# Local attention taken half by half: the next half's projection laid between the present half's tiles, on one Trainium2 core

## Chip, cores and metric

The kernel runs on 1 core of one Trainium2 chip. The metric is the device time of one execution in microseconds; the time of the kernel before is the median of 3 runs.

## The reference, cut to what matters

The whole reference is a two-layer model on 4 sequences of 1024 tokens with 128 features (4096 tokens). The change touches the attention of its last block, which runs twice (two layers, each followed by a feed-forward):

```python
def local_attention(q, k, v):                       # 8 heads of 64, WINDOW = 64
    bq = q.reshape(b, h, w, WINDOW, d) * QK_SCALE
    ...
    bk, bv = (look_around(bk), look_around(bv))     # each window and the one before it
    sim = jnp.einsum('bhwid,bhwjd->bhwij', bq, bk)
    mask = (i < j) | (i > j + WINDOW) | (j == -1)
    attn = jax.nn.softmax(jnp.where(mask, -big, sim), axis=-1)
    return jnp.einsum('bhwij,bhwjd->bhwid', attn, bv)

def _layer(x, wqkv, qs, ksc, wo, ...):
    h = shift_token(x)                              # half of the features one token later
    q, k, v = jnp.split(h @ wqkv, 3, axis=-1)
    q = l2norm(q) * qs
    k = l2norm(k) * ksc
    q, k = rotary_xpos(q, k)
    x = x + local_attention(q, k, v) @ wo
    ...
```

## The kernel before

The program is a row of stages, each with an instruction stream per engine written out by hand; waits are semaphore counts. No scheduler reorders anything: each engine does its instructions in the order of its stream. The stage of the change is `local_attention` (called twice). The features lie on the 128 partitions and the tokens along the free axis.

A batch is a sequence of 1024 tokens; it has two halves of 512 tokens. For each batch the stage does two phases, one after the other:

- **Projection**, 16 units `u`. A unit is 128 features (two heads) of q or of k for one half. `project` (L1532) makes two products `a` = 0 and 1 of 128x512, the plain one and the one with each head's two halves exchanged, which the rotary step needs; each is three fp32r matmuls (`product`, L94: high and low parts). ACT squares the plain product (`square`, L1710), DVE multiplies both by the tables out of PSUM (`rotate`, L1816), POOL adds the two (`add`, L1933) into `q`, or into `tsum` for k. PE sums the squares over a head (`squares_k`, L1555; `squares_q`, L1564), ACT makes inverse norms (L1717, L1722; for q L1730, L1734), DVE scales k (`scale`, L1830). q's norms are turned by PE (`turn_norms`, L1572) and left in `rnq` (L1838).
- **Scoring**, 16 steps `H`. A step is a tile of 128 tokens and four of the eight heads. PE makes the scores (`scores`, L1602), DVE adds the mask and takes the maximum (`maximum`, L1848) and makes the bias (L1857), ACT takes four exponentials with their sums (L1750), DVE inverts the sums (`inverse_sum`, L1865), POOL divides the probabilities in two parts (`divide`, L1938), PE transposes them (`turn`, L1620), DVE copies them to SBUF (`evacuate`, L1874), PE multiplies by the values (`values`, L1638), and after every second step ACT writes the tile's output (`leave_out`, L1757).

At the batch's end PE multiplies by the output weights (`output`, L1648) and DVE adds into `y` (`leave_output`, L1880); the next batch's value products (`value_product`, L94) lie between the two outputs. The eight PSUM banks serve both phases: units go by turns to banks 0 and 2 or 1 and 3, scores to 0 and 1 or 2 and 3, transposes to 4 or 5, outputs to 6 or 7. The scratch of the one phase also lies in buffers of the other (`turned`, `tsum` in `oT`; `ms` in `sqk`; `pr` in `sqq`). What orders the phases on PE is plain loops:

```python
for n in range(NU):                       # L1658
    if n + 1 < NU:
        project(NU * b + n + 1)
    ...
for H in range(h0, h0 + NH2):             # L1672
    if H + 2 < h0 + NH2:
        scores(H + 2)
    turn(H)
    if H > h0:
        values(H - 1)
```

Of the kernel before, what the change touches and what calls it, by code (L numbers as in the profile page):

```python
# [1432 lines left out]
def local_attention(nc, tag, W, loads, loaded, tables_loaded, y, tables, dc, ident, masks, norm_bias, ln_bias):  # L1433
# [7 lines left out]
    NU = 16  # L1441
    NI = L // QT
    NK = NU // 2
    NH2 = 2 * NI
    RP = 3
    blocks, zsel, sel8 = dc[:, 0:P], dc[:, P:P + 32], dc[:, P + 32:P + 40]
    with PhaseMemory(nc, tag) as m:
# [4 lines left out]
        oT = m.sb("oT", [P, 4, L])  # L1452
        sh_hi = m.sb("sh_hi", [P, 2, TILE])
        sh_lo = m.sb("sh_lo", [P, 2, TILE])
        sqk = m.sb("sqk", [P, 2, TILE])
# [3 lines left out]
        qn = m.sb("qn", [P, 2, TILE])  # L1459
        rnq = m.sb("rnq", [P, NI, HF])  # L1460
# [5 lines left out]
        turned = oT[:, 0:2, :].rearrange("q e (a n) -> q e a n", a=2)  # L1466
        tsum = oT[:, 2:4, :].rearrange("q e (a n) -> q (e a) n", a=2)
        ms = sqk[:, :, :].rearrange("q e (c n) -> q e c n", n=QT)
        pr = sqq[:, 0:RP, :].rearrange("q e (c n) -> q e c n", n=QT)
        prT = qn  # L1470
        bank = [m.ps(f"bank{n}", [P, 512]) for n in range(8)]
# [4 lines left out]
        pq_done = m.sem("pq_done")  # L1476
# [22 lines left out]
        ev_done = [m.sem(f"ev_done{n}") for n in range(2)]  # L1499
# [5 lines left out]
        def unit(u):  # L1505

            n = u % NU
            return n // 8, n % 2, n % 8 // 2

        def slot(H):  # L1510

            return H // 2 % NI, H % 2

        with nc.Block() as block:
            @block.sync
            def _(sp):
                for dst, src in loads:
                    sp.dma_start(dst, src).then_inc(loaded, 16)
                for b in range(NB):
                    for j in range(2):  # L1520
                        t0, t1 = 4 * j, min(4 * j + 4, NI - 1)
                        sp.wait_ge(v_done, NI * b + 4 * j + 4)
                        if b > 0:
                            sp.wait_ge(av_done, NH2 * (b - 1) + 2 * min(4 * j + 5, NI))
                        if b == 0 and j == 0:
                            sp.wait_ge(init, 2)
                        sp.dma_start(v_mid[WIN:P, t0:t0 + 4, :], v[0:WIN, t0:t0 + 4, :]).then_inc(mid_in[j], 16)
                        sp.dma_start(v_mid[0:WIN, t0 + 1:t1 + 1, :], v[WIN:P, t0:t1, :]).then_inc(mid_in[j], 16)

            @block.tensor  # L1530
            def _(pe):
                def project(u):  # L1532
                    b, n = divmod(u, NU)
                    j, z, r = unit(u)
                    if n < 2 and b > 0:
                        pe.wait_ge(y_done, 2 * (b - 1) + n + 1)
                    if n >= 2:
                        pe.wait_ge(sq_done, u - 1)
                        pe.wait_ge(turned_done, u - 1)
                    if n % 8 == 0:  # L1540
                        pe.wait_ge(parts_done, 2 * b + j + 1)
                    for a in range(2):
                        last = product(nc, bank[2 * a + n % 2][:, :], [w[:, 2 * z + a, r * P:(r + 1) * P] for w in W["qk"]],
                                       (sh_hi[:, j, :], sh_lo[:, j, :]), True, True)
                    last.then_inc(pq_done, 1)

                def squares_k(u):
                    b = u // NU
                    ku = u // 2
                    pe.wait_ge(sq_done, u + 1)  # L1550
                    if ku % NK >= 2:
                        pe.wait_ge(ln_done, ku - 1)
                    else:
                        pe.wait_ge(v_done, NI * (b + 1) - 1 + ku % NK)
                    nc.tensor.matmul(bank[4 + ku % 2][:, :], blocks, sqk[:, ku % 2, :], start=True, stop=True).then_inc(kss_mm, 1)  # L1555

                def squares_q(b, j):
                    pe.wait_ge(sq_done, NU * b + 8 * j + 7)
                    if j == 0 and b > 0:
                        pe.wait_ge(oc_done, NI * b)  # L1560
                    if j == 1:
                        pe.wait_ge(lnq_done, 2 * b + 1)
                    for r in range(4):
                        last = nc.tensor.matmul(bank[6][32 * r:32 * r + 32, :], zsel, sqq[:, r, :], start=True, stop=True)  # L1564
                    last.then_inc(qn_mm, 1)

                def turn_norms(b, j):
                    pe.wait_ge(rnT_done, 2 * b + j + 1)
                    if j == 1:
                        pe.wait_ge(rnq_done, 2 * b + 1)  # L1570
                    for i in range(4):
                        last = nc.tensor.matmul(bank[7][:, i * HF:(i + 1) * HF], qn[:, 1, i * QT:(i + 1) * QT], sel8,  # L1572
# [3 lines left out]
                def value_product(b, t):  # L1576
                    if b > 0 and t < 2:
                        pe.wait_ge(ev_done[t], NI * b)
                    if t >= 2:
                        pe.wait_ge(v_done, NI * b + t - 1)  # L1580
                    pe.wait_ge(parts_done, 2 * b + t // 4 + 1)
                    product(nc, bank[4 + t % 2][:, :], [x[:, t // 4, t % 4 * P:(t % 4 + 1) * P] for x in (sh_hi, sh_lo)],
                            W["v"], True, True).then_inc(v_mm, 1)

                def scores(H):
                    b = H // NH2
                    i, hf = slot(H)
                    if hf == 0 and i % 4 == 0:
                        pe.wait_ge(sum_done, NU * b + 2 * i + 7)
                        pe.wait_ge(k_done, NK * b + i + 4)  # L1590
                    if H % NH2 >= 2:
                        pe.wait_ge(max_done, 4 * H - 4)
                    else:
                        pe.wait_ge(sq_done, NU * b + NU)
                        pe.wait_ge(turned_done, NU * b + NU)
                    for rr in range(2):
                        r = 2 * hf + rr
                        for z in range(2):
                            rows = slice(z * WIN, (z + 1) * WIN)
                            for e in range(2):  # L1600
                                c0 = i * QT + e * WIN
                                last = nc.tensor.matmul(bank[2 * hf + z][e * WIN:(e + 1) * WIN, rr * KW:(rr + 1) * KW],  # L1602
# [3 lines left out]
                def turn(H):  # L1606
                    b = H // NH2
                    i, hf = slot(H)
                    if H % NH2 >= 2:
                        pe.wait_ge(ev_done[hf], H // 2)  # L1610
                    else:
                        pe.wait_ge(ln_done, NK * (b + 1))
                    for p in range(2):
                        pe.wait_ge(pn_done, 2 * H + p + 1)
                        for c in (2 * p, 2 * p + 1):
                            last = turn_block(bank[4 + hf], c, pr[:, H % RP, c, :])
                    last.then_inc(t_done, 1)

                def turn_block(to, c, block):
                    return nc.tensor.transpose(to[:, c * QT:(c + 1) * QT], block, ident)  # L1620

                def values(H):
                    g, b = H // 2, H // NH2
                    i, hf = slot(H)
                    pe.wait_ge(ev_done[hf], g + 1)
                    if hf == 0:
                        if i >= 2:
                            pe.wait_ge(oc_done, g - 1)
                        else:
                            pe.wait_ge(rnq_done, 2 * b + 2)  # L1630
                        if i % 4 == 0:
                            pe.wait_ge(mid_in[i // 4], 32 * (b + 1))
# [935 lines left out]
```

## Time and profile before

| what | us |
|---|---|
| median of 3 runs | 2282.08 (2274.61 to 2282.09) |
| the profiled execution, its own time | 2274.97 |
| its span in the profile | 2273.2 |
| first attention, first to last instruction | 1362.9 to 1729.2 |
| second attention | 1813.0 to 2179.2 |

The profile shows PE busy for 88% of the span, DVE 75%, ACT 57%, POOL 43%; the mean granted clock of TensorE is 0.951 of full speed. A busy PE counts matmuls whose ends overlap, so the shares are read beside the starts of instructions in the timeline. The chain of waits that ended last lies in the final feed-forward and does not reach the attention, so the attention is read from its own windows.

### The profile page before, as it was taken

The numbers are of one execution on the slowest core, as the hardware profiler recorded it, in microseconds if no ns is written. First come the engines' busy times: TensorE is split into PE (matmuls) and PEld (weight loads), VectorE is DVE, ScalarE is ACT, GpSimd is POOL, SyncE is SP. The second block draws the span as 40 slices with busy tenths as digits, with TensorE's granted clock in tenths as the row PEclk, the third lists the DMA queues.
The fourth block names the chain that finished last, engine by engine and source line by source line (L and its number), as shares of the span: only waits on it lengthen the run. The fifth ranks groups of instructions, "written<-read, shape, count | busy, mean of one in ns | idle before, by whom it ended". The sixth has DMA issues, their size and how long they took to land. (4 is left out here: it accounts for less than half of the span.)

```text
span 2273.2 us, 41657 instructions
## 1 busy us (share of the span) xinstructions
PE 1990.6 (88%) x14076; PEld 1253.0 (55%) x14076; DVE 1699.2 (75%) x4337; ACT 1303.7 (57%) x2668; POOL 978.7 (43%) x879
## 2 busy tenths in 40 slices
PE   6968988877999998859999968989898789899886
PEld 3313333345777776437777726655565566556644
DVE  3659999947888887658888846686676866866766
ACT  5954444434666665315444536685776566857765
POOL 0359999930000000534444424454353454544534
PEclk9979999988999999869999989999999999999999
DMA  1023232212121110361220011101100011011000
GB/s 65 7 75 138 84 128 94 74 75 77 38 75 38 38 38 38 127 196 43 57 57 27 12 70 45 36 2 36 29 9 29 10 36 36 2 36 36 2 1 37
DMA packets 44529, 116.70 MB, mean 51 GB/s; under 512 B 5416, under 2 KB 14400, under 8 KB 41856
## 3 DMA queue, kind: packets, MB, share of 16 engines
q1 hardware_dynamic: 44320, 114.06, 16.5%
q8 instruction: 113, 1.85, 0.3%
q14 instruction: 96, 0.79, 0.1%
HBM read 82.71 MB, written 16.12 MB: 43 GB/s over the span
## 5 line engine op out<-in xcount | busy, mean ns | idle before, releaser
L552 DVE TENSOR_TENSOR_SCAN ms_st<-ms_ring,ms_inp 128x1024 f32<-128x1024 f32 x128 | 286.1, 2277 | 3.3 <-ACT ms_ring L508 1.1
L593 PE MATMUL ms_p_y<-ms_st,k_consts 128*128 128x512 f32 x512 | 251.2, 614 | 33.0 <-DVE ms_st L552 32.6
L1750 ACT ACTIVATE at_sqq<-at_sqk,at_nb,at_rnq 128x128 f32<-128x128 f32 x512 | 245.8, 482 | 16.9 <-DVE at_nb L1857 14.6
L830 ACT ACTIVATE mo_hid<-mo_p_up,b_gw 128x512 f32<-128x512 f32 x256 | 169.3, 691 | 131.6 <-PE mo_p_up L94 130.9
L1816 DVE SCALAR_TENSOR_TENSOR at_oT<-at_bank,d_dv,d_tables 128x512 f32<-128x512 f32 x256 | 180.7, 747 | 83.0 <-ACT at_sqq L1710 43.2
L508 ACT ACTIVATE ms_ring<-a_delta 128x1024 f32<-128x1024 f32 x128 | 131.5, 1028 | 170.0 <-DVE ms_st L552 170.0
L1938 POOL TENSOR_TENSOR at_sqq<-at_sqq,at_rs 128x256 f32<-128x256 f32 x256 | 162.2, 648 | 152.6 <-DVE at_rs L1865 150.6
L1311 ACT ACTIVATE ba_pT<-ba_p_t 128x512 f32<-128x512 f32 x240 | 133.0, 595 | 162.6 <-PE ba_p_t L1195 160.6
L1162 POOL TENSOR_SCALAR_AFFINE_SELECT ba_pT<-ba_pT 128x512 f32<-128x512 f32 x224 | 138.3, 634 | 169.5 <-ACT ba_pT L1311 168.2
L593 PEld LDWEIGHTS ms_p_y<-ms_st,k_consts 128*128 128x128 f32 x512 | 88.3, 189 | 194.0 <-DVE ms_st L552 124.0
L87 DVE TENSOR_TENSOR mo_hid_lo<-mo_hid,mo_hid_hi 128x512 fp32r<-128x512 f32 x256 | 173.5, 691 | 15.1 <-ACT mo_hid_hi L834 9.7
L1933 POOL TENSOR_TENSOR at_q<-at_oT 128x512 f32<-128x512 f32 x64 | 101.7, 1589 | 186.8 <-DVE at_oT L1816 185.8
L1329 DVE CUSTOM_DVE_ANT_0 ba_dump<-ba_p_s,c_cm,ba_gmin 128x256 f32<-128x256 f32 x384 | 162.4, 478 | 22.0 <-PE ba_p_s L1177 20.6
L2334 POOL MEMSET c_kst<- 128x1024 f32 x8 | 7.3, 950 | 391.6 <-POOLq L2357 391.6
L523 POOL TENSOR_TENSOR ms_inp<-a_w,a_h 128x1024 f32<-128x1024 f32 x64 | 149.1, 2376 | 10.3 <-DVE ms_st L552 9.5
L523 POOL TENSOR_TENSOR ms_inp<-a_w,ms_B_rest 128x1024 f32<-128x1024 f32 x64 | 149.0, 2374 | 1.4 <-DVE ms_st L552 1.4
L1620 PE MATMUL at_bank<-k_consts,at_sqq 128*128 128x128 f32 x512 | 112.6, 315 | 39.6 <-POOL at_sqq L1938 35.7
L94 PE MATMUL at_bank<-at_sh_hi,d_qk_w_hi 128*128 128x512 f32 x256 | 125.0, 488 | 17.2 <-DVE at_oT L1816 17.2
L1177 PE MATMUL ba_p_s<-c_kst,c_qx 128*128 128x256 f32 (+1 forms) x512 | 120.0, 323 | 13.3 <-DVE ba_mask_r L82 7.9
L1848 DVE CUSTOM_DVE_ANT_0 at_sqk<-at_bank,d_masks 128x128 f32<-128x128 f32 x512 | 117.9, 286 | 12.3 <-PE at_bank L1602 10.7
L1177 PEld LDWEIGHTS ba_p_s<-c_kst,c_qx 128*128 128x128 f32 x512 | 86.8, 199 | 50.5 <-DVE ba_nmx L1329 23.0
L94 PE MATMUL mo_p_up<-mo_h_hi,b_w_hi 128*128 128x512 f32 x256 | 102.6, 401 | 5.5 <-DVE mo_h_lo L87 5.5
(262 smaller groups left out, 5172.3 us busy)
## 6 DMA issues: line engine op xcount, KB each, us to landing
a_h<-B_scratch SPq DMA_DIRECT2D x32, 512.0 KB
ms_B_rest<-B_scratch SPq DMA_DIRECT2D x32, 512.0 KB, 4.2
mo_wb<-w_scratch SPq DMA_DIRECT2D x8, 2048.0 KB
at_v_mid<-at_v SPq DMA_DIRECT2D x24, 512.0 KB, 4.4
qk_scratch<-c_hi SPq DMA_DIRECT2D x32, 256.0 KB, 4.7
c_kst<-qk_scratch SPq DMA_DIRECT2D x16, 416.0 KB
c_qx<-qk_scratch SPq DMA_DIRECT2D x64, 104.0 KB
bw_w_full<-in_W SPq DMA_DIRECT2D x2, 2048.0 KB
```

Source lines behind the costliest of these rows:

```text
L87: return engine.tensor_tensor(lo.bitcast(F32R), full, hi, ALU.subtract)
L94: last = nc.tensor.matmul(out, w[i].bitcast(F32R), x[j].bitcast(F32R), start=start and n == 0, stop=stop and n == 2)
L523: nc.gpsimd.tensor_tensor(inp[:, at % NI, :], w[:, c, b * L:(b + 1) * L], row(n), ALU.mult).then_inc(inp_done, 1)
L552: nc.vector.tensor_tensor_scan(st[:, at % NT, :], ring[at % ND][:, :], inp[:, at % NI, :], 0.0, ALU.mult, ALU.add).then_inc(st_done, 1)
L593: last = nc.tensor.matmul(p_y[:, c, a, :], ident, st[:, at % NT, a * TILE:(a + 1) * TILE], start=False, stop=n == NS - 1)
L830: nc.scalar.activation(hid[:, i, :], p_up[:, i, :], ACT.Gelu_apprx_tanh, bias=bias).then_inc(gelu_done, 1)
L1162: nc.gpsimd.affine_select(out=pT[:, n % RP, :, :], in_=pT[:, n % RP, :, :], pattern=[[0, 4], [side, QT]], compare_op=ALU.is_ge, fill=0.0, ...
L1177: last = nc.tensor.matmul(p_s[:, e, G % 2 * W2:G % 2 * W2 + k1 - k0], qx[:, slot, 4 * G + s, c0:c0 + QT].bitcast(F32R), kst[:, g // NI8 % ...
L1329: nc.vector.tensor_tensor_reduce(dump[:, u % 2, 0:width], p_s[:, G // 2, G % 2 * W2:G % 2 * W2 + width], mask_s[:, 1 if g % NI8 == 1 else ...
L1750: nc.scalar.activation(pr[:, H % RP, c, :], ms[:, H % 2, c, :], ACT.Exp, bias=nb[:, H % 2, c:c + 1], scale=rnq[:, i, 4 * hf + c:4 * hf + c ...
L1816: last = nc.vector.scalar_tensor_tensor(out=turned[:, u % 2, a, :], in0=bank[2 * a + u % 2][:, :], scalar=W["scales"][:, 2 * z + a:2 * z + ...
L1938: nc.gpsimd.tensor_tensor(part, part, rs[:, H % 2, 2 * p:2 * p + 2].unsqueeze(2).to_broadcast([P, 2, QT]), ALU.mult).then_inc(pn_done, 1)
```

## The change

The unit of work becomes a half (512 tokens, `s` = 0 to 7, 8 units and 8 steps each). All engines now walk one list of slots `g` = -11 to 67: slot `g` (with `s, h = divmod(g, 8)`) holds step `g` of the scoring and unit `u = g + 11` of the projection (`LEAD` = 11), which belongs to the next half, or to the one after for the last three slots of a half. The units come in the order q0 k0 q1 k1 q2 q3 k2 k3 (`UNITS`). The rest of a half's work has fixed slots: value products, sums of squares, norms, the output of the half before (its first two matmuls at the end of slot 2, the other two in slot 3) and its addition to `y` (end of slot 3).

On PE a unit's product `a` = 1 stands before the step's transposes and `a` = 0 after them; each of the two has a semaphore of its own (`pq_done[a]`). The buffers shared by the phases are parted, `oT` holds one half, `tsum` 2 buffers. Each PSUM bank now has one purpose, so units, scores, transposes and outputs each have a single buffer (units 0 to 7 also use the score banks by turns). The arithmetic, the kinds of instruction and their number are the same: 128 units, 128 steps.

```diff
-        turned = oT[:, 0:2, :].rearrange("q e (a n) -> q e a n", a=2)
...
-        bank = [m.ps(f"bank{n}", [P, 512]) for n in range(8)]
+        p_unit = [m.ps(f"p_unit{a}", [P, 512]) for a in range(2)]
+        p_score = [m.ps(f"p_score{z}", [P, 512]) for z in range(2)]
+        p_turn = m.ps("p_turn", [P, 512])
+        p_out = m.ps("p_out", [P, 512])
+        p_k = m.ps("p_k", [P, 512])
+        p_v = m.ps("p_v", [P, 512])
...
+        def slots():
+
+            for g in range(-LEAD, NS2 * NH2 + 4):
+                yield g, g // NH2, g % NH2
...
+                def project(u, a):
+                    s, n = divmod(u, NU)
+                    z, r = UNITS[n]
+                    done = u - 1 if u <= NU else u
+                    if u >= 2:
+                        pe.wait_ge(turned_done, 2 * done - a)
+                        if a == 0:
+                            pe.wait_ge(sq_done, done)
...
+                def squares_k(s, n):
+                    ku = 4 * s + n
+                    pe.wait_ge(sq_done, NU * s + K_UNITS[n] + 1)
+                    if n == 2 and s >= 2:
+                        pe.wait_ge(y_done, s - 1)
...
                 pe.wait_ge(tables_loaded, 48)
-                for b in range(NB):
...
+                for g, s, h in slots():
+                    if is_score(g + 2):
+                        scores(g + 2)
+                    if h == 3 and is_half(s - 1):
+                        output(s - 1, 1)
+                    if h == 7 and is_half(s + 2):
+                        squares_k(s + 2, 0)
+                    if h in (1, 4, 5) and is_half(s + 1):
+                        squares_k(s + 1, (1, 4, 5).index(h) + 1)
+                    if is_unit(g + LEAD):
+                        project(g + LEAD, 1)
+                    if is_score(g):
+                        turn(g)
+                    if is_unit(g + LEAD):
+                        project(g + LEAD, 0)
+                    if is_score(g - 1):
+                        values(g - 1)
+                    if h == 2 and is_half(s - 1):
+                        output(s - 1, 0)
+                    if h == 3 and is_half(s + 1):
+                        squares_q(s + 1)
+                    if h == 5 and is_half(s + 1):
+                        turn_norms(s + 1)
+                    if h == 6 and is_half(s + 2):
+                        value_product(s + 2, 0)
+                    if h in (0, 1, 4) and is_half(s + 1):
+                        value_product(s + 1, (0, 1, 4).index(h) + 1)
...
+                for g, s, h in slots():
+                    for c in (0, 1):
+                        if is_score(g + 1):
+                            exponential(g + 1, c)
...
+                    for c in (2, 3):
+                        if is_score(g + 1):
+                            exponential(g + 1, c)
+                    if is_unit(g + LEAD):
+                        square(g + LEAD)
...
+                for g, s, h in slots():
+                    if is_score(g + 2):
                         for c in range(4):
-                            maximum(H, c)
...
+                            maximum(g + 2, c)
+                    if h == 6 and is_half(s + 1):
+                        leave_norms(s + 1)
+                    if is_score(g + 2):
+                        bias(g + 2)
+                    if h == 0 and is_half(s + 1):
+                        scale(s + 1, 0)
+                    if h in (2, 5, 6) and is_half(s + 1):
+                        scale(s + 1, (2, 5, 6).index(h) + 1)
+                    if is_unit(g + LEAD):
+                        rotate(g + LEAD)
+                    if is_score(g + 1):
+                        inverse_sum(g + 1, 0)
+                        inverse_sum(g + 1, 1)
+                    if is_score(g):
+                        evacuate(g)
+                    if h == 3 and is_half(s - 1):
+                        leave_output(s - 1)
+                    if h == 0 and 0 <= s < NS2 - 2:
+                        split_upper(s + 2)
+                    if h == 1 and 0 <= s < NS2 - 2:
+                        split_lower(s + 2)
...
+                for g, s, h in slots():
+                    if is_unit(g + LEAD):
+                        add(g + LEAD)
+                    if is_score(g + 1):
+                        divide(g + 1, 0)
+                        divide(g + 1, 1)
```

PE before, at the change from projection to scoring of the first batch (the last unit's plain and exchanged products in banks 1 and 3, sums of squares, two steps' scores, a step's transposes):

```order
L94 MATMUL at0_bank1<-at0_sh_hi,d_qk_w_lo 128x512
L94 MATMUL at0_bank3<-at0_sh_hi,d_qk_w_hi 128x512
L94 MATMUL at0_bank3<-at0_sh_lo,d_qk_w_hi 128x512
L94 MATMUL at0_bank3<-at0_sh_hi,d_qk_w_lo 128x512
L1555 MATMUL at0_bank5<-at0_sqk,d_dc 128x512
L1564 MATMUL at0_bank6<-at0_sqq,d_dc 32x512 x4
L1602 MATMUL at0_bank0<-at0_k,at0_q 64x128 x2
```

PE in the change, slot 2 of the second half (product 1 in `p_unit1`, transposes L1629, product 0 in `p_unit0`, values L1646, first part of the output L1657, scores L1619):

```order
L94 MATMUL at0_p_unit1<-at0_sh_hi,d_qk_w_hi 128x512
L94 MATMUL at0_p_unit1<-at0_sh_lo,d_qk_w_hi 128x512
L94 MATMUL at0_p_unit1<-at0_sh_hi,d_qk_w_lo 128x512
L1629 MATMUL at0_p_turn<-k_consts,at0_pr 128x128 x4
L94 MATMUL at0_p_unit0<-at0_sh_hi,d_qk_w_hi 128x512
L94 MATMUL at0_p_unit0<-at0_sh_lo,d_qk_w_hi 128x512
L94 MATMUL at0_p_unit0<-at0_sh_hi,d_qk_w_lo 128x512
L1646 MATMUL at0_p_out<-at0_prT,at0_v_mid 64x64 x2
```

A step's transposes now stand between the two products of a unit, where before all of a batch's products stood ahead of all its transposes.

POOL before, at the end of the first batch's additions (L1933) and its divisions (L1938):

```order
L1933 TENSOR_TENSOR at0_oT<-at0_oT 128x512
L1933 TENSOR_TENSOR at0_q<-at0_oT 128x512
L1933 TENSOR_TENSOR at0_oT<-at0_oT 128x512
L1938 TENSOR_TENSOR at0_sqq<-at0_sqq,at0_rs 128x256 x32
L1933 TENSOR_TENSOR at0_q<-at0_oT 128x512
```

POOL in the change, inside the first half (L1908 is the addition, L1913 the division):

```order
L1908 TENSOR_TENSOR at0_tsum<-at0_turned 128x512
L1913 TENSOR_TENSOR at0_pr<-at0_pr,at0_rs 128x256 x2
L1908 TENSOR_TENSOR at0_q<-at0_turned 128x512
L1913 TENSOR_TENSOR at0_pr<-at0_pr,at0_rs 128x256 x2
L1908 TENSOR_TENSOR at0_q<-at0_turned 128x512
```

The run of 32 divisions is broken up: each slot has one addition, and the two divisions of the next step stand behind it.

## Rows read from the trace of the kernel before

**Rows 1.** Windows: the first attention stage, then pieces of it.
```profile
core 0: us, PE busy (x) PEld busy (x) DVE busy (x) ACT busy (x) POOL busy (x), PEclk, DMA share, GB/s
1362.90:1730.00 367.10, 327.30 (x3040) 215.86 (x3040) 252.45 (x968) 250.98 (x721) 173.76 (x194) 0.96 0.10 24
...
1372.70:1409.00 36.30, 33.39 (x142) 22.14 (x144) 26.69 (x40) 21.09 (x36) 22.94 (x16) 1.00 0.21 48
1409.00:1450.00 41.00, 34.40 (x570) 23.77 (x568) 33.35 (x199) 36.89 (x138) 20.73 (x32) 0.96 0.01 3
1498.00:1505.00 7.00, 4.75 (x68) 2.83 (x60) 5.55 (x33) 6.28 (x19) 2.13 (x4) 0.87 0.01 2
1505.00:1515.00 10.00, 9.83 (x145) 7.12 (x144) 7.62 (x49) 8.75 (x36) 4.66 (x8) 0.75 0.01 3
```

**Rows 2.** Waits in the first attention: engine line waited for, us, times, longest.
```profile
POOL at_q L1933 <- DVE at_oT L1816: 92.9, 24, 18.0
POOL at_sqq L1938 <- DVE at_rs L1865: 75.7, 72, 4.0
```

**Rows 3.** Timeline, scoring: start us, us, engine line operation xcount [idle before <-releaser].
```profile
1424.30 0.35 DVE L1865 RECIPROCAL at_rs<-at_den 128x2 f32<-128x2 f32 x2
...
1424.55 1.18 POOL L1938 TENSOR_TENSOR at_sqq<-at_sqq,at_rs 128x256 f32<-128x256 f32 x2 [1.11 <-DVE at_rs L1865]
1424.57 0.69 DVE L1874 COPY at_qn<-at_bank 128x512 f32<-128x512 f32 x1
...
1425.78 0.20 PEld L1620 LDWEIGHTS at_bank<-k_consts,at_sqq 128*128 128x128 f32 x2 [0.31 <-POOL at_sqq L1938]
...
1426.15 0.20 PEld L1638 LDWEIGHTS at_bank<-at_qn,at_v_mid 128*64 128x64 f32 x4 [0.17 <-issue]
...
1426.77 0.42 PEld L1602 LDWEIGHTS at_bank<-at_k,at_q 64*64 64x64 f32 x16
...
1427.36 0.20 PEld L1620 LDWEIGHTS at_bank<-k_consts,at_sqq 128*128 128x128 f32 x2 [0.17 <-issue]
...
1429.01 1.45 POOL L1938 TENSOR_TENSOR at_sqq<-at_sqq,at_rs 128x256 f32<-128x256 f32 x2 [1.20 <-DVE at_rs L1865]
...
1429.58 0.42 DVE L82 CAST at_sh_hi<-d_y 128x512 fp32r<-128x512 f32 x1
```

**Rows 4.** Timeline, projection.
```profile
1376.15 0.19 PEld L94 LDWEIGHTS at_bank<-at_sh_hi,d_qk_w_hi 128*128 128x128 f32 x1 [0.69 <-issue]
...
1376.72 0.40 PE L94 MATMUL at_bank<-at_sh_hi,d_qk_w_lo 128*128 128x512 f32 x1
...
1376.96 0.39 PE L94 MATMUL at_bank<-at_sh_hi,d_qk_w_hi 128*128 128x512 f32 x1
...
1377.85 1.41 DVE L1816 SCALAR_TENSOR_TENSOR at_oT<-at_bank,d_dv,d_tables 128x512 f32<-128x512 f32 x2 [0.50 <-PE at_bank L94]
...
1379.34 1.29 POOL L1933 TENSOR_TENSOR at_q<-at_oT 128x512 f32<-128x512 f32 x1 [0.63 <-DVE at_oT L1816]
...
1381.93 0.58 ACT L1710 ACTIVATE at_sqq<-at_bank 128x512 f32<-128x512 f32 x1
...
1382.55 0.75 DVE L1816 SCALAR_TENSOR_TENSOR at_oT<-at_bank,d_dv,d_tables 128x512 f32<-128x512 f32 x1 [0.30 <-ACT at_sqq L1710]
```

**Rows 5.** The additions' line (L1933): durations ns min/median/max, first and last start.
```profile
L1933 POOL TENSOR_TENSOR at_q<-at_oT x32: 1287/1674/1744, 1376.2 to 1676.3; 128x512 f32<-128x512 f32 x32
L1933 POOL TENSOR_TENSOR at_oT<-at_oT x32: 1269/1286/1291, 1377.4 to 1678.5; 128x512 f32<-128x512 f32 x32
```

**Rows 6.** Timeline, end of the first attention.
```profile
1720.62 7.13 PE L1648 MATMUL at_bank<-at_oT,d_wo_w 128*128 128x512 f32 x16
...
1727.79 1.39 DVE L1880 TENSOR_TENSOR d_y<-at_bank,d_y 64x512 f32<-64x512 f32 x2 [2.04 <-PE at_bank L1648]
```

**Rows 7.** A group of the first attention, 8 calls: xcount | busy us, mean ns.
```profile
L1564 PE MATMUL at_bank<-at_sqq,d_dc 128*32 128x512 f32 x64 | 8.5, 605 | 0.0
```

**Rows 8.** DMA issues of the page: KB each, median us from issue to landing.
```profile
at_v_mid<-at_v SPq DMA_DIRECT2D x24, 512.0 KB, 4.4
```

More of the change, by code:

```diff
@@ L1531, in _ @@
             def _(pe):
[L1532 to L1562, printed above, removed]
+                def project(u, a):
[6 more added lines that the diff above has]
+                            pe.wait_ge(sq_done, done)
+                    if n == 0:
+                        pe.wait_ge(parts_done, s + 1)
+                    product(nc, unit_banks(u)[a][:, :], [w[:, 2 * z + a, r * P:(r + 1) * P] for w in W["qk"]],
+                            (sh_hi[:, s % 2, :], sh_lo[:, s % 2, :]), True, True).then_inc(pq_done[a], 1)
@@ L1641, in values @@
                                     start=True, stop=True)
                     last.then_inc(av_done, 1)
-                def output(b, j):
-                    pe.wait_ge(oc_done, NI * b + 4 * j + 4)
-                    pe.wait_ge(max_done, 4 * NH2 * (b + 1))
-                    for r in range(4):
-                        last = nc.tensor.matmul(bank[j][:, :], W["wo"][:, r, :], oT[:, r, j * TILE:(j + 1) * TILE],
-                                                start=r == 0, stop=r == 3)
-                    last.then_inc(wo_mm, 1)
@@ new lines, in output @@
+                def output(s, part):
+                    if part == 0:
+                        pe.wait_ge(oc_done, NT * s + 4)
+                        pe.wait_ge(ln_done, min(4 * (s + 2) + 2, 4 * NS2))
+                    for r in (2 * part, 2 * part + 1):
+                        last = nc.tensor.matmul(p_k[:, :], W["wo"][:, r, :], oT[:, r, :], start=r == 0, stop=r == 3)
+                    if part == 1:
+                        last.then_inc(wo_mm, 1)
+                pe.wait_ge(tables_loaded, 48)
@@ L1878, in leave_output @@
+                def leave_output(s):
+                    dve.wait_ge(wo_mm, s + 1)
                     for half in (0, 1):
[L1879 to L1880 removed]
+                        yt = token_shifted(y, s, half)
+                        last = nc.vector.tensor_tensor(yt, p_k[half * 64:half * 64 + 64, :], yt, ALU.add)
                     last.then_inc(y_done, 1)
[L1883 to L1885 removed]
+                for s in range(2):
+                    split_upper(s)
+                    split_lower(s)
```

413 lines of the change are left out of this document (158 added, 255 removed).

## The prediction

> **What bounds the kernel now.** I read the page first (the span, the engines' shares, the chain that ended last), then the windows of the two attention stages, then the waits, and last the timeline of single slots. The chain that ended last lies wholly in the last feed-forward, so it says nothing of this stage. The stage has two regimes [rows 1]: in a batch's projection PE is busy 33.39 of 36.30 us and ACT 21.09; in its scoring ACT is busy 36.89 of 41.00 and PE 34.40. Over the first stage PE has 327.30 us of work, DVE 252.45, ACT 250.98, POOL 173.76. POOL stands idle most: 92.9 us before additions and 75.7 us before divisions [rows 2]. The stage runs from 1362.9 to the end of the last addition into y, 1727.79 + 1.39 = 1729.2 [rows 6]: 366.3 us, or 45.8 for each of 8 halves. PE's work alone is 327.30 / 8 = 40.9 per half, so overlap of the two regimes could win at most some 5 us per half, less what it costs to fill and empty the pipeline. That is the room.
>
> **What the change puts in its place: a ring through all engines.** Nothing is added or removed in work (128 units, 128 steps); all is order. Per half DVE has 31.6 us, ACT 31.4 and POOL 21.7 (each window sum over 8) [rows 1], so no engine but PE is near a bound by throughput. But the new order closes a loop that did not exist. In a slot PE makes the transposes of step g and only then product 0 of unit u. ACT squares that product, DVE rotates it, POOL adds it; only behind this addition on POOL stand the two divisions of step g+1; and the transposes of step g+1 wait for them. So one slot can't be shorter than once round. Let D be the end of the second division:
>
> - PE takes up the last two transposes .05 later (POOL 1424.55 + 1.18 = 1425.73, load at 1425.78) and its next load comes at 1426.15 [rows 3]: .42.
> - Three matmuls of product 0, from the first load at 1376.15 to the end of the third, 1376.72 + .40 [rows 4]: .97.
> - ACT's square .60 (the one at 1381.93 took .58) [rows 4], with .03 to start: .63.
> - DVE's second rotation: .75, beginning 1382.55 where ACT ended 1382.51 [rows 4]: .79.
> - POOL: start .08 after DVE (1377.85 + 1.41 = 1379.26, then 1379.34) and 1.29 [rows 4], 1.286 the median of the k additions [rows 5]: 1.37.
> - Two divisions: 1.18 [rows 3].
>
> Sum 5.36 us per slot, 42.9 per half, already more than PE's 40.9 and all but 3 of the 45.8 of today.
>
> **What lies on top of the ring.** First, POOL loses time while DVE runs an operation wholly in SBUF: the addition beside `scale` has a median of 1.674 against 1.286 for the k additions [rows 5], and a pair of divisions beside the first part of the split takes 1.45 against 1.18 [rows 3]. In the change both parts of the split fall behind `evacuate`, beside the addition: .27 and .39. The four `scale` begin when the divisions are nearly over; their cost lies between nothing and .39, and I take .15, the nearer end being nothing: .6. Together 1.26 per half.
>
> Second, PE has slack in a slot, but not for everything put there. After product 0 (three matmuls, 1376.96 less 1376.15 = .81 to the next load [rows 4]) come values .62 and the scores .59 (starts 1426.15, 1426.77, 1427.36 [rows 3]) and product 1, .70: at about D + 3.1 PE is ready, and the last transposes start at D + 5.4. With .25 for the first two transposes, some 2 us are free. Value products (three matmuls, .70), `squares_k` (two passes of .43, .86), `squares_q` (8.5 / 8, 1.06 [rows 7]) and `turn_norms`, taken alike, come to 1.9 at most between two steps' transposes, and fit. The output does not: 16 passes take 7.13 less a last overlap [rows 6], so .43 a pass and 3.44 for the 8 of a half, and both parts lie between the transposes of slot 2 and of slot 3. PE then gets to the last transposes at D + 3.14 + 3.44 + .25 = 6.83 instead of 5.41: **1.4 more**.
>
> Third, the added wait: `squares_k` at slot 4 shares its bank with the output and so waits for `leave_output`, which stands last in slot 3 on DVE: after the rotation (D + 2.81), the inverse sums .35 and the copy .69 [rows 3], then 1.39 [rows 6], about D + 5.3. Behind that wait PE holds `squares_k` .86, product 1 .70 and the transposes .25, so the last transposes start at 7.15 instead of 5.4: **1.75 more**. In both stretched slots everything else (ACT's next exponentials, DVE's maxima) has time.
>
> The DMAs that copy v to `v_mid` keep their order on SP's queue; a half's last values leave ACT in slot 5, and the next half's first product with them comes some 4 slots, over 20 us, later, against 4.4 us to landing [rows 8]: no cost.
>
> A full half is then 42.9 + 1.26 + 1.4 + 1.75 = **47.3 us**, the first half (no output before it) 44.1.
>
> **The sum for one attention.** The pipeline fills: 1.5 us to the first matmul, 11 units at today's 36.30 / 16 = 2.27 [rows 1], five value products 3.5, two steps' scores 1.2, the stretch at the lower clock 1.0 (an estimate), and from the last unit's square to the first division pair 3.97: 36.2 to D of step 0. Then 53 slots carry a unit: 44.1 + 5 x 47.3 + 5 slots of the seventh half (5 x 5.36, two `scale`, both stalls: 30.3) = 310.9. Ten slots with steps alone at today's scoring pace of 41.00 / 16 = 2.56 at most; without the edges of that window I take 2.35: 23.5, and 3 (an estimate from the output's 3.44) for the output that falls among them. After the last division: transposes .4, copy .7, values .6, output copy .6, output 3.4, addition 1.4 and some .7 of hand-overs: 7.8. Together 36.2 + 310.9 + 23.5 + 3 + 7.8 = 381.4, against 366.3: **15.1 slower per attention, 30.2 for the two**. On the profiled execution's own 2274.97 (1.7 beyond its span) that is 2305.2. That execution lies 7.1 below the median and near the lowest run; I put the forecast half that gap higher, at **2309 us**. This is the likeliest case, 0.60, and by itself goes from 2279 to 2332: below, the two stalls at half (3.15 / 2 in 6 halves, 9 per attention) and `scale` at nothing (.6 in 6.6 halves, 4); above, `scale` at .39 each (6 per attention) and additions .1 longer (5).
>
> **The rivals.**
>
> *The extras vanish (0.20).* The ring stands, but PE finds the output's and the wait's time elsewhere, and POOL is not held up: 53 x 5.36 = 284, and with the same ends 355: 12 less than today per attention, 2274.97 - 24 = 2251, faster than before. For it: ring times are sums of isolated waits, and POOL's starts are rough. Against: each stall is an order written out on PE, with no other instruction to put before it. It decides if a full half is under (366.3 - 70.5) x 8 / 53 = 44.6, that is, if less than 1.8 of the 4.4 us of extras is real.
>
> *PE becomes the bound (0.08).* If the ring does not hold, a slot costs PE's 40.9 / 8: 53 x 5.11 = 271, 341 with the ends, 2225. The Trainium skill (Perfetto Trace Analysis, Optimization Strategy) holds that where the most contended engine changes from regime to regime, interleaving the regimes may help. The windows show just such a change of engine, and by that rule alone this rival's time would be the forecast. Against it: the additions and divisions are one queue in program order.
>
> *All additions are slow (0.07).* If the copy and the maxima also hold POOL up, as `scale` does, each slot has an addition of 1.67: .39 x 53 = 20 more per attention, about 2350.
>
> *The clock falls (0.05).* Before, in 1498 to 1505 PE was busy 4.75 of 7 us, and the next 10 us were granted .75 of full speed, between the levels 1.2 and 2.4 GHz [rows 1]. In the change PE waits some 2 us in most slots. PE's work at full clock is about 40.9 x .96 = 39.3 per half, so a mean grant under 39.3 / 47.3 = .83 would make PE the bound; at .75 a half takes 52.4, 5.1 more, 34 per attention, 2377. For the present: the scoring of before has waits too, at .96. The Trainium skill (TensorE: Matmul & The Clock Gate, A second HAM failure mode) speaks against the change here: a kernel whose PE paused briefly as it went round its PSUM banks was seen to fall to the lower clock again and again. By that rule this rival would be the forecast; the scoring windows agree with it only at the batch's boundary.
>
> **How the numbers follow.** Changes under 0.5% can't be told from none here. Of the forecast's 0.60, about 0.13 lies within 0.5% of before. Faster by more: 0.20 + 0.08 = 0.28. The same: 0.13. Slower: 0.47 + 0.07 + 0.05 = 0.59. The range leaves out PE as the bound and the fallen clock, and reaches from just under the vanished extras to the slow additions: 2240 to 2352.
>
> **What would show it.** Right: in the middle of a stage the divisions (L1913) recur every 5.3 to 5.5 us in slots 5 to 8, with the addition (L1908) directly before them and POOL idle until DVE's rotation; PE waits for POOL before its transposes (L1629); in slot 3 PE reaches them late behind the output (L1657); in slot 4 PE stands before `squares_k` (L1573) until DVE's `leave_output`; a half is about 47 us. Wrong: PE without waits and halves of 41 us; additions at 1.67 in all slots; a granted clock under .83; or a slot clearly under 5.2, which would mean that the ring is not closed as I read it.

## The result and the profile after

The changed kernel takes 2315.01 us (median of 4 runs, 2311.13 to 2316.03) against 2281.57 of the kernel before beside it (4 runs): ratio 1.0157, interval 1.0142 to 1.0172, slower by 33 us. The profiled execution takes 2311.13 with a span of 2309.4, 36.2 over the span before. The two attentions hold 34.7 of that. The first runs from the first cast to the end of the last addition into `y`, 1743.15 + 1.39 - 1360.59 = 384.0 us against 366.3, the second from 1830.76 to 2212.62 + 1.39, 383.3 against 366.2:

```profile
1360.59 0.55 DVE L82 CAST at_sh_hi<-d_y 128x512 fp32r<-128x512 f32 x1 [0.79 <-PEq L51]
...
1743.15 1.39 DVE L1860 TENSOR_TENSOR d_y<-at_p_k,d_y 64x512 f32<-64x512 f32 x2 [5.17 <-PE at_p_k L1657]
...
1830.76 0.55 DVE L82 CAST at_sh_hi<-d_y 128x512 fp32r<-128x512 f32 x1 [0.87 <-PEq L51]
...
2212.62 1.39 DVE L1860 TENSOR_TENSOR d_y<-at_p_k,d_y 64x512 f32<-64x512 f32 x2 [5.17 <-PE at_p_k L1657]
```

The windows of the changed kernel, first the stage, then pieces of it (to set beside [rows 1]):

```profile
core 0: us, PE busy (x) PEld busy (x) DVE busy (x) ACT busy (x) POOL busy (x), PEclk, DMA share, GB/s
1360.50:1745.00 384.50, 333.11 (x3040) 208.84 (x3040) 262.53 (x968) 247.76 (x721) 168.24 (x194) 0.96 0.10 23
...
1450.00:1498.00 48.00, 42.27 (x402) 25.93 (x400) 34.51 (x126) 32.39 (x95) 22.19 (x25) 1.00 0.10 24
...
1442.50:1446.00 3.50, 3.50 (x36) 2.48 (x35) 2.39 (x5) 2.81 (x8) 1.87 (x2) 0.51 0.00 0
1446.00:1450.00 4.00, 4.00 (x38) 2.75 (x31) 2.08 (x11) 1.69 (x6) 0.73 (x2) 1.00 0.00 0
```

No engine's work grew much (PE 333.11 us against 327.30) and none is full in the half 1450 to 1498. The engines wait for each other in turn. The waits of the first attention, against [rows 2]: POOL's waits for the inverse sums fall from 75.7 us to 16.2, and it now waits for the rotations before nearly every addition; PE waits for the divisions and for the addition into `y`.

```profile
POOL at_tsum L1908 <- DVE at_turned L1799: 101.8, 31, 4.5
POOL at_q L1908 <- DVE at_turned L1799: 89.7, 32, 5.0
...
PE at_p_turn L1629 <- POOL at_pr L1913: 30.8, 36, 2.5
...
POOL at_pr L1913 <- DVE at_rs L1848: 16.2, 12, 3.7
...
PE at_p_k L1573 <- DVE d_y L1860: 8.7, 6, 1.4
```

POOL's queue over one half, additions and pairs of divisions (idle time before them in brackets; some additions left out). The spacing between the ends of two pairs is the length of a slot:

```profile
1445.35 1.38 POOL L1913 TENSOR_TENSOR at_pr<-at_pr,at_rs 128x256 f32<-128x256 f32 x2
...
1451.85 1.64 POOL L1913 TENSOR_TENSOR at_pr<-at_pr,at_rs 128x256 f32<-128x256 f32 x2
...
1457.48 1.19 POOL L1913 TENSOR_TENSOR at_pr<-at_pr,at_rs 128x256 f32<-128x256 f32 x2
1463.11 1.27 POOL L1908 TENSOR_TENSOR at_tsum<-at_turned 128x512 f32<-128x512 f32 x1 [4.45 <-DVE at_turned L1799]
1464.34 1.18 POOL L1913 TENSOR_TENSOR at_pr<-at_pr,at_rs 128x256 f32<-128x256 f32 x2
1469.69 1.27 POOL L1908 TENSOR_TENSOR at_tsum<-at_turned 128x512 f32<-128x512 f32 x1 [4.17 <-DVE at_turned L1799]
1470.91 1.71 POOL L1913 TENSOR_TENSOR at_pr<-at_pr,at_rs 128x256 f32<-128x256 f32 x2
...
1476.64 1.19 POOL L1913 TENSOR_TENSOR at_pr<-at_pr,at_rs 128x256 f32<-128x256 f32 x2
1480.60 1.28 POOL L1908 TENSOR_TENSOR at_tsum<-at_turned 128x512 f32<-128x512 f32 x1 [2.77 <-DVE at_turned L1799]
1481.84 1.19 POOL L1913 TENSOR_TENSOR at_pr<-at_pr,at_rs 128x256 f32<-128x256 f32 x2
...
1487.02 1.71 POOL L1913 TENSOR_TENSOR at_pr<-at_pr,at_rs 128x256 f32<-128x256 f32 x2
...
1492.71 1.38 POOL L1913 TENSOR_TENSOR at_pr<-at_pr,at_rs 128x256 f32<-128x256 f32 x2
```

The ends lie 6.76, 5.18, 6.85, 7.10, 5.21, 5.20, 5.70 and 5.36 apart. The three quiet ones (5.18, 5.21, 5.20) are the bare ring; 6.85 and 7.10 are the two stretched slots; in 5.70 and 5.36 the pair takes 1.71 and 1.38 instead of 1.19. The first, 6.76, holds a fall of the clock, of which more below.

The timeline of all engines, first the second part of the split, then the output and the wait behind it, two of the `scale` (L1812), and one quiet slot:

```profile
1451.16 1.28 DVE L87 TENSOR_TENSOR at_sh_lo<-d_y,at_sh_hi 128x512 fp32r<-128x512 f32 x1
...
1455.22 1.98 PE L1657 MATMUL at_p_k<-at_oT,d_wo_w 128*128 128x512 f32 x4
...
1457.73 1.99 PE L1657 MATMUL at_p_k<-at_oT,d_wo_w 128*128 128x512 f32 x4
...
1460.25 0.60 PE L1629 MATMUL at_p_turn<-k_consts,at_pr 128*128 128x128 f32 x4
...
1463.67 1.38 DVE L1860 TENSOR_TENSOR d_y<-at_p_k,d_y 64x512 f32<-64x512 f32 x2
...
1465.19 1.10 PE L1573 MATMUL at_p_k<-at_sqk,d_dc 128*128 128x512 f32 x2 [1.45 <-DVE d_y L1860]
...
1471.47 0.68 DVE L1812 SCALAR_TENSOR_TENSOR at_k<-at_rn,at_tsum 128x512 f32<-128x512 f32 x1
...
1477.28 1.10 DVE L1812 SCALAR_TENSOR_TENSOR at_k<-at_rn,at_tsum 128x512 f32<-128x512 f32 x1
...
1477.88 0.20 PEld L1629 LDWEIGHTS at_p_turn<-k_consts,at_pr 128*128 128x128 f32 x2 [0.31 <-POOL at_pr L1913]
1478.05 0.19 PEld L94 LDWEIGHTS at_p_unit<-at_sh_hi,d_qk_w_hi 128*128 128x128 f32 x1
...
1478.62 0.40 PE L94 MATMUL at_p_unit<-at_sh_hi,d_qk_w_lo 128*128 128x512 f32 x1
...
1479.06 0.60 ACT L1705 ACTIVATE at_sqk<-at_p_unit 128x512 f32<-128x512 f32 x1 [1.34 <-PE at_p_unit L94]
...
1479.77 0.75 DVE L1799 SCALAR_TENSOR_TENSOR at_turned<-at_p_unit,d_dv,d_tables 128x512 f32<-128x512 f32 x1 [0.73 <-ACT at_sqk L1705]
```

Read the quiet slot as the round trip of the prediction: divisions end 1476.64 + 1.19 = 1477.83; PE is at product 0 at 1478.05 (.22), through it at 1479.02 (.97), ACT to 1479.66 (.64), DVE to 1480.52 (.86), POOL's addition to 1480.60 + 1.28 = 1481.88 (1.36), divisions to 1481.84 + 1.19 = 1483.03 (1.15). Sum 5.20, and every engine waited for the one before it. In the output slot the four transposes start at 1460.25, 1.6 after POOL had finished at 1458.67: there PE is late, not POOL.

### The profile page after: what moved, and what is told of

It is laid out like the page before. It is cut to its first block and busy times, and to the rows that moved or that the text cites. A ratio compares the mean times of both kernels' runs of the same rounds, so it can differ in the third digit from the quotient of the medians.

```text
span 2309.4 us, 41877 instructions
## 1 busy us (share of the span) xinstructions
PE 2004.0 (87%) x14076; PEld 1239.4 (54%) x14076; DVE 1719.6 (74%) x4337; ACT 1298.3 (56%) x2668; POOL 968.4 (42%) x879
## 5 line engine op out<-in xcount | busy, mean ns | idle before, releaser
L1799 DVE SCALAR_TENSOR_TENSOR at_turned<-at_p_unit,d_dv,d_tables 128x512 f32<-128x512 f32 x240 | 179.3, 748 | 183.7 <-ACT at_sqk L1705 69.7
L1742 ACT ACTIVATE at_pr<-at_ms,at_nb,at_rnq 128x128 f32<-128x128 f32 x512 | 246.5, 485 | 4.9 <-DVE at_nb L1840 4.8
L1913 POOL TENSOR_TENSOR at_pr<-at_pr,at_rs 128x256 f32<-128x256 f32 x256 | 175.3, 705 | 32.7 <-DVE at_rs L1848 32.6
L1908 POOL TENSOR_TENSOR at_tsum<-at_turned 128x512 f32<-128x512 f32 x64 | 81.7, 1277 | 202.8 <-DVE at_turned L1799 202.7
L1629 PE MATMUL at_p_turn<-k_consts,at_pr 128*128 128x128 f32 x512 | 98.6, 292 | 69.0 <-POOL at_pr L1913 61.2
L1908 POOL TENSOR_TENSOR at_q<-at_turned 128x512 f32<-128x512 f32 x64 | 82.0, 1282 | 178.9 <-DVE at_turned L1799 178.9
L94 PE MATMUL at_p_unit<-at_sh_hi,d_qk_w_hi 128*128 128x512 f32 x240 | 139.7, 582 | 13.9 <-DVE at_sh_lo L87 13.9
L1831 DVE CUSTOM_DVE_ANT_0 at_ms<-at_p_score,d_masks 128x128 f32<-128x128 f32 x512 | 117.8, 286 | 24.6 <-PE at_p_score L1619 21.8
L1629 PEld LDWEIGHTS at_p_turn<-k_consts,at_pr 128*128 128x128 f32 x512 | 58.4, 143 | 120.0 <-issue 61.3
```

Source lines behind the costliest of these rows:

```text
L94: last = nc.tensor.matmul(out, w[i].bitcast(F32R), x[j].bitcast(F32R), start=start and n == 0, stop=stop and n == 2)
L1629: last = nc.tensor.transpose(p_turn[:, c * QT:(c + 1) * QT], pr[:, H % RP, c, :], ident)
L1742: nc.scalar.activation(pr[:, H % RP, c, :], ms[:, H % 2, c, :], ACT.Exp, bias=nb[:, H % 2, c:c + 1], scale=rnq[:, i, 4 * hf + c:4 * hf + c ...
L1799: nc.vector.scalar_tensor_tensor(out=turned[:, u % 2, a, :], in0=unit_banks(u)[a][:, :], scalar=W["scales"][:, 2 * z + a:2 * z + a + 1], i ...
L1908: nc.gpsimd.tensor_tensor(dst, turned[:, u % 2, 0, :], turned[:, u % 2, 1, :], ALU.add).then_inc(sum_done, 1)
L1913: nc.gpsimd.tensor_tensor(part, part, rs[:, H % 2, 2 * p:2 * p + 2].unsqueeze(2).to_broadcast([P, 2, QT]), ALU.mult).then_inc(pn_done, 1)
```

## The experiments

**Theory A** is the prediction's: the ring, closed by POOL's addition ahead of the divisions and by the transposes ahead of product 0, with the stretched slots on top. **Theory B**: TensorE's own work and its clock set the half, and the order of the rest doesn't matter. All ratios below are to the kernel before, measured beside each run, with medians of 2277.05 to 2281.32; 1.0157 is the changed kernel's.

**1. The addition into `y` earlier** (on DVE, moved up within slot 3):

```diff
+                    if h == 3 and is_half(s - 1):
+                        leave_output(s - 1)
                     if is_unit(g + LEAD):
                         rotate(g + LEAD)
...
-                    if h == 3 and is_half(s - 1):
-                        leave_output(s - 1)
```

> The two DVE instructions that add the output product to y are put ahead of the rotation in step 3 of a half, instead of behind the copy of the turned probabilities; all else is the changed kernel. Theory A (the ring through the POOL addition sets a half, and on top of it come two stretched steps, of which that at k's sum of squares in step 4 waits for y to be updated): the interval between divisions that is 7.1 us becomes about 5.3, so 1.8 us less in 6 of the 8 halves of each attention, about 21 us in all: 2294 us. It can give some of it back where the addition holds up the rotation of step 3, which the ring passes through: then 2294 to 2305. Theory B (TensorE's own work and its clock set a half, and the stretched steps only show where it has most to do): no change, 2310 to 2320.

Measured 2291.61, ratio 1.0062 [1.0044, 1.0079], some 2 us better than A. PE no longer waits for `y` at L1573, and the spacing of 7.10 became 5.69, not 5.3: the .5 that stays is `scale` beside a division, which experiment 5 takes away. The profiled execution also has fewer falls of the clock than the changed kernel's, in four of the ten full halves of both attentions against seven, at some 1.1 us each; A had no term for that.

**2. Divisions first** (POOL and DVE):

```diff
-                    if is_unit(g + LEAD):
-                        add(g + LEAD)
                     if is_score(g + 1):
                         divide(g + 1, 0)
                         divide(g + 1, 1)
+                    if is_unit(g + LEAD):
+                        add(g + LEAD)
```

and on DVE the two `inverse_sum` likewise ahead of `rotate`.

> On POOL the two divisions of a step stand ahead of the addition, on DVE the two reciprocals ahead of the rotation; all else is the changed kernel. The divisions then no longer wait for the unit of the same step, so the ring goes over two steps. Theory A (the ring of 5.2 us a step bounds): the quiet steps fall from 5.2 us to what TensorE's own work takes, some 4.7 to 5.1, and a part of the stretch at the output product goes; a half of 47 becomes 42 to 44, so 20 to 33 us off each attention: 2250 to 2275. Theory B (TensorE bounds): no quiet step shortens, 2305 to 2320.

Measured 2218.29, ratio 0.9745 [0.9728, 0.9761]: the ring was the bound, and with it open the kernel beats the one before. A half takes 40.1 us, under the 42 to 44 expected. I had bounded the gain by slots of 4.7 to 5.1 each; in fact slots now differ widely (3.4 to 6.3) and level out over the half, since none has to wait for its own unit. In this window of one half PE is nearly full, at full clock, and only the wait for `y` is left on it:

```profile
1438.00:1478.00 40.00, 38.64 (x384) 25.19 (x380) 32.42 (x122) 30.27 (x91) 19.78 (x24) 1.00 0.12 28
```

```profile
PE at_p_k L1573 <- DVE d_y L1860: 4.0, 3, 1.3
```

(waits of PE, 1438 to 1558: three halves).

**3. Products together** (PE; both products of a unit ahead of the transposes again):

```diff
+                    if is_unit(g + LEAD):
+                        project(g + LEAD, 0)
                     if is_score(g):
                         turn(g)
-                    if is_unit(g + LEAD):
-                        project(g + LEAD, 0)
```

> On TensorE the unit's second product is put back ahead of the transposes, so both stand together as in the kernel before; lead and everything else are the changed kernel's. Theory A: the transposes no longer stand between a division and the product that the next addition needs, so the ring goes over two steps, and the time comes out much as in the run with the divisions first: 2250 to 2280. Theory B: no change, 2305 to 2320. A third reading, that parting the products is what makes the longer lead useful: slower than 2330.

Measured 2239.17, ratio 0.9839 [0.9822, 0.9855]. So the ring can be cut at PE too, and the parting of the products alone turns a gain of 1.6% into a loss of 1.6%. A half is 41.4, 1.3 more than in experiment 2: the output slot (6.56) and the wait for `y` (6.15) are still there.

**4. The addition twice** (POOL):

```diff
+                    nc.gpsimd.tensor_tensor(dst, ...).then_inc(added, 1)
+                    pool.wait_ge(added, u + 1)
                     nc.gpsimd.tensor_tensor(dst, ...).then_inc(sum_done, 1)
```

> POOL makes each rotation's addition twice, the second behind the first, with the same operands and result; all else is the changed kernel. Theory A: each of the 53 steps that hold a unit and a score step gets longer by one addition, 1.28 us, where it isn't already stretched by something else: between 40 and 53 steps in each attention, 100 to 136 us in all: 2415 to 2451. Theory B (POOL is busy for some 25 us of a half of 47, so another 10 us fit): under 20 us, below 2335.

Measured 2473.96, ratio 1.0864 [1.0842, 1.0885]: 159 us more where A had at most 136 and B under 20. B is out. Some slots take 6.5 us (1763.64 to 1770.15), the ring's 5.20 and one addition of 1.28; most take 7.0 to 7.4, as A's sum missed two things. The timeline shows the first: DVE's `bias` (L1841 here), four columns wide, takes 1.08 us and ends with the second addition, and `scale` (L1813) behind it then falls beside the first division, so the pair takes 1.71.

```profile
1493.08 1.29 POOL L1911 TENSOR_TENSOR at_tsum<-at_turned 128x512 f32<-128x512 f32 x1
...
1493.30 1.08 DVE L1841 SCALAR_TENSOR_TENSOR at_nb<-at_mx,at_rnq 128x4 f32<-128x4 f32 x1
1494.31 0.68 DVE L1813 SCALAR_TENSOR_TENSOR at_k<-at_rn,at_tsum 128x512 f32<-128x512 f32 x1
1494.32 1.71 POOL L1916 TENSOR_TENSOR at_pr<-at_pr,at_rs 128x256 f32<-128x256 f32 x2
```

The second is the clock granted to TensorE, in the windows of the two slots that follow: behind a slot with PE busy 4.64 of 7.06 us it is .61 of full speed in the next, nearer the lower level of 1.2 GHz than the upper of 2.4, and PE is then busy without a break, 7.38 of 7.38.

```profile
1496.03:1503.09 7.06, 4.64 (x50) 3.37 (x50) 4.66 (x16) 3.81 (x11) 4.21 (x4) 0.92 0.48 111
1503.09:1510.47 7.38, 7.38 (x48) 4.73 (x47) 3.03 (x13) 3.57 (x11) 3.70 (x5) 0.61 0.01 2
```

**5. `scale` between the two rotations** (DVE):

```diff
+                    if is_unit(g + LEAD):
+                        rotate(g + LEAD, 1)
                     if h == 0 and is_half(s + 1):
                         scale(s + 1, 0)
...
                     if is_unit(g + LEAD):
-                        rotate(g + LEAD)
+                        rotate(g + LEAD, 0)
```

> On DVE the scaling of k stands between the two rotations of its step instead of ahead of both; all else is the changed kernel. In the changed kernel's trace the second division beside it takes 1.14 us against .61, at two places of a half. Theory A1 (DVE's scaling and POOL's division, both from SBUF to SBUF, run one behind the other): between the rotations POOL is idle, so every division takes .61 and the two intervals of 5.64 to 5.70 us become 5.2; it is .5 less at two places of 6 to 7 halves, 6 to 7 us in each attention: 2299 to 2304. Theory B1 (the long division is only its wait for DVE as the profile draws it, and the ring is held by the rotation behind the scaling anyway): no change, 2312 to 2318. Third: the scaling between the rotations delays the second one, which the ring passes through: up to .68 at four places, 2320 to 2355.

Measured 2297.35, ratio 1.0082 [1.0068, 1.0096], just better than the best end of A1. A part of that is the clock: in the profiled execution two of ten full halves have a fall of it, against seven before. In POOL's queue (divisions are L1914 here) the pairs of slots 4 and 7 are back to 1.19; those beside the split stay at 1.37 and 1.63:

```profile
1444.91 1.37 POOL L1914 TENSOR_TENSOR at_pr<-at_pr,at_rs 128x256 f32<-128x256 f32 x2
...
1450.32 1.63 POOL L1914 TENSOR_TENSOR at_pr<-at_pr,at_rs 128x256 f32<-128x256 f32 x2
...
1462.84 1.19 POOL L1914 TENSOR_TENSOR at_pr<-at_pr,at_rs 128x256 f32<-128x256 f32 x2
...
1469.44 1.19 POOL L1914 TENSOR_TENSOR at_pr<-at_pr,at_rs 128x256 f32<-128x256 f32 x2
```

The pair of slot 4 now ends at 1469.44 + 1.19 = 1470.63, 6.60 after the pair before it (1462.84 + 1.19 = 1464.03): 1.4 over the ring is what the wait for `y` costs by itself.

**6. The output's first part at the start of slot 2** (PE):

```diff
+                    if h == 2 and is_half(s - 1):
+                        output(s - 1, 0)
                     if h == 3 and is_half(s - 1):
                         output(s - 1, 1)
...
-                    if h == 2 and is_half(s - 1):
-                        output(s - 1, 0)
```

> On TensorE the first part of the output product stands at the start of step 2 of a half instead of at its end, so its two parts lie in two gaps between transposes and no longer in one; all else is the changed kernel. Theory A (a gap between transposes has some 2 us to spare, and the two parts of 1.72 each overfill the one before step 3): the interval of 6.85 becomes 5.2 to 5.3; the one before it, with a value product beside the first part, grows by 0 to .5; the wait at k's sum of squares behind it stays at 7.1. In all 1.1 to 1.6 less in 6 halves of each attention, 13 to 20 us: 2295 to 2302. Theory B (it is TensorE's work as such that sets the half): no change, 2311 to 2319.

Measured 2293.26, ratio 1.0058 [1.0044, 1.0072], a little better than expected. The spacing of 6.85 became 5.17, the one before it 5.41, and 7.10 stayed: parted over two gaps the output costs .2, in one gap 1.7.

**7 and 8. The edits together** (2 and 1; 2, 1 and 6):

> Both edits of before together: divisions ahead of the addition on POOL (reciprocals ahead of the rotation on DVE), and the addition into y ahead of the rotation in step 3. Theory A with the ring open (TensorE, 38.6 of 40.0 us busy in that run, is the bound, and the wait of up to 1.3 us at k's sum of squares is the last one left to it): a half of 40.1 becomes 38.8 to 39.2, so 6 to 8 us off each attention: 2202 to 2207. Rival (TensorE's idle time only moves to the next wait): 2214 to 2222.

> The divisions ahead of the addition, the addition into y ahead of the rotation, and the first part of the output product at the start of step 2. With the ring open the gaps between transposes are no longer bounded, so theory A expects nothing from the third edit by itself: within 0.3% of the run with the first two, 2198 to 2212. If the gaps still bind (TensorE held between two steps' transposes by something other than the addition), 10 us or more below that run.

Measured 2199.24, ratio 0.9646 [0.9631, 0.9660], and 2198.05, ratio 0.9629 [0.9610, 0.9647]. The first is some 3 us better than A's bracket; a half takes 38.8, and the third edit adds nothing that can be told from none. In the window of the seventh run PE is full and waits for no other engine, so its own work is the bound there (a half of run 8 shows the same, 38.57 of 38.60):

```profile
1438.00:1478.00 40.00, 39.97 (x397) 25.85 (x387) 33.93 (x124) 31.68 (x94) 20.80 (x25) 1.00 0.12 28
```

**9 and 10. The two halves of edit 2 by themselves** (POOL's order alone; DVE's order alone):

> Only the POOL half of the edit of the run with the divisions first: the divisions ahead of the addition on POOL, the reciprocals behind the rotation on DVE as in the changed kernel. Theory A (the addition on POOL is the link that closes the ring at 5.2 us): a shorter ring is left, through the rotation and the reciprocals, 5.2 less the addition's 1.37 plus some .2 for the reciprocals, so 4.0 to 4.2 us, under TensorE's 4.8 a step; most of the gain stays: 2218 to 2245. Rival (what held the divisions is the reciprocals' place behind the rotation): no change, 2305 to 2320.

> Only the DVE half of that edit: the reciprocals ahead of the rotation on DVE, POOL's order as in the changed kernel. Theory A: the divisions still stand behind the addition on POOL, and the addition behind the rotation, so nothing changes, 2305 to 2320, or the rotation comes .2 to .3 later in each step where the reciprocals wait for the exponentials, 2320 to 2345. Rival: the ring opens, 2215 to 2250.

Measured 2228.57, ratio 0.9784 [0.9767, 0.9800], and 2312.35, ratio 1.0147 [1.0130, 1.0165], the changed kernel's. The order of two pieces in POOL's program carries 3.7% of the kernel: the addition's place ahead of the divisions is the link that closes the ring. DVE's order, worth nothing by itself, brings another 10 us once POOL's is swapped (2228.57 against 2218.29 of run 2).

## Why the prediction came out as it did

The forecast was slower by the ring and what lies on it, 2309 us; it is 2315. Term by term, with D the end of a step's second division:

| term, us | predicted | measured | from |
|---|---|---|---|
| ring, a quiet slot | 5.36 | 5.20 | the slot to 1483.03 |
| both parts of the split | .66 | .62 | pairs of 1.37 and 1.63 less 1.19, run 5 |
| `scale`, four in a half | .6 | 1.0 | 5.70 - 5.20 here, 7.10 - 6.60 by run 5 |
| output in one gap | 1.4 | 1.65 | 6.85 - 5.20 |
| wait for `y` | 1.75 | 1.4 | run 5 |
| full half | 47.3 | 46.2, or 47.3 | without and with a fall of the clock |

(8 x 5.20 + .62 + 1.0 + 1.65 + 1.4 = 46.3.)

The ring is shorter than its sum because PE goes from the last transposes to product 0 in .22, where I had taken the .42 that it needs before `values` [rows 3]; DVE takes .07 more. The lump of 7.10 at slot 4 agreed with the 7.11 forecast (5.36 + 1.75) for a wrong reason: the wait is 1.4, and .5 of the lump is `scale` beside a division. The step on `scale` failed. I had the four begin when the divisions are nearly over and took .15 each, by the nearer end. In fact two cost nothing and two cost .5: the one at 1471.47 starts between the two divisions and the second of them ends .47 after it, so the pair takes 1.71. The bound that I drew from additions (1.674 against 1.286 [rows 5]) was too low for a division. The split came to nearly its forecast by another way, too: I had the additions beside its parts grow, but it was DVE that waited (the part at 1451.16 takes 1.28 where the shortest takes .69), and the divisions behind the addition that took longer. The additions themselves were never slowed, so the third rival was not the case:

```profile
L1908 POOL TENSOR_TENSOR at_q<-at_turned x64: 1267/1285/1300, 1366.6 to 2160.7; 128x512 f32<-128x512 f32 x64
L1908 POOL TENSOR_TENSOR at_tsum<-at_turned x64: 1267/1275/1301, 1369.0 to 2174.2; 128x512 f32<-128x512 f32 x64
```

Past the filling the clock wasn't in the forecast's sum. Once in most halves, after the quiet slots in which PE waits for POOL, the granted clock is .51 for 3.5 us (1442.5 to 1446), the level of 1.2 GHz, and PE needs the next 4 us to catch up: 6.76 where the slot takes 5.64 in halves without it. In the first attention four of the five full halves before the seventh have it, 0.9 to 1.1 us each; those five take 47.1 on average. That this lies so near the forecast's 47.3 is luck: the ring is 1.3 shorter per half (8 x .16), and the extras, .3 larger, and the clock fill most of that up again. The rival of a fallen clock, at .83 or less over the half, was not the case: .96 over the stage. The Trainium skill (TensorE: Matmul & The Clock Gate, A second HAM failure mode) puts such a rise and fall down to short pauses of PE; the trace agrees in kind, and in the runs with the ring open (2, 3, 7, 8 and 9) the full halves are granted 1.00. But pauses alone don't decide: ahead of the fall PE waits 1.45 and .59 us for the divisions (from 1438.97 to 1441.41), and the next half has the same two waits, 1.46 and .59, and no fall. What decides stays open.

The filling took 37.1 us to the first D (1397.7) against 36.2, the tail 7.9 against 7.8. The steps without a unit took 2 us more than forecast: the output falls between two of them, which take 5.9 and 3.7 us. The attention came to 384.0 against 381.4.

Of the rivals, *the extras vanish* fell with runs 1 and 6, where an extra is taken away and its price is saved. *PE becomes the bound* was the right time for another kernel: its 2225 is about what runs 2 and 9 reach when the ring is open (2218, 2229). The rule that the prediction took from the Trainium skill (Perfetto Trace Analysis, Optimization Strategy), that interleaving the regimes may help, is borne out by those runs (.9745, .9784) and not by the changed kernel: the order within the queues decided.

## What to carry to other kernels

When two stages are laid into each other, draw every engine's queue for one step and follow the waits round: if the path comes back to its start within the step, its sum is the step's length, however idle each engine is. Cut it at the engine where two independent pieces stand in one queue, by putting first the piece that the other stage waits for; the swap on POOL alone was worth 3.7% here. Then look at what is left between two waits on the fullest engine, and at which operations of DVE and POOL fall beside each other.

## What the runs showed of the hardware

Where an operation of DVE and one of POOL, both with all inputs in SBUF, fell beside each other, one of them stood until the other's instruction was nearly or wholly over. `bias`, .16 us by itself, took 1.08 beside an addition (run 4); a division of .61 took 1.14 beside `scale`; `scale` itself, .68, took 1.10 when a division had started first (1477.28). Operations that read one operand from PSUM were not held: rotations stay at .75 and the additions into `y` at .69 beside POOL's work. The Trainium skill (SBUF — State Buffer, Who interferes with whom) states that a DVE instruction with two inputs in SBUF contends with a POOL instruction that reads SBUF, that the lock on the ports they share is exclusive, and that the order of issue decides which of the two is blocked. The trace agrees, with the 1.08 that ends within .02 of the addition.

Longer waits of PE came with a lower clock: with the addition doubled, the mean clock granted in the first attention's steady part is .87 (1402 to 1750) against .97 (1402 to 1700 of the changed kernel), and a slot that runs at .61 takes 7.38, .9 more than the ring and the added instruction.
